# Second cross attention: score products on row tiles, rings of four, a new order on all engines

## What was changed

- The groups are cut the other way: group g is the heads of the 32 rows from 32g, so its score product takes only those rows (a row tile of 32 x 128) and the four tiles stand on different rows of the array. The keys are spread once per sequence, by one mask "own" that is the same for all groups, and not once per group.
- The mask's addend becomes a row-tiled product of a constant 1/32 (part) with the mask rows.
- Scores, minima, sums, probabilities before and after division have four buffers, one for each group; the transposed probabilities have two sets of four; the transpositions use two PSUM banks, g % 2. The value products of a sequence are issued together, and their result shares a bank with two projections.
- GpSimd makes all four divisions. ScalarE copies groups 0 and 2, VectorE groups 1 and 3.
- The order of every engine is written anew as one cyclic step, run also for sequence numbers below 0 and above 63, with what lies outside left out.

```diff
@@ -82,6 +82,17 @@
             step(2 * j + r, r, False)
     for b in range(n - tail, n):
         step(b, b % 2, b == n - 1)
+def over_sequences_and_ends(eng, step, before, after, head=2, tail=6):
+    for b in range(-before, head):
+        step(b, b % 2)
+    with eng.Fori(head // 2, (B - tail) // 2) as j:
+        for r in range(2):
+            step(2 * j + r, r)
+    for b in range(B - tail, B + after):
+        step(b, b % 2)
 def over_fours(eng, step, n, head, tail):
@@ -1830,22 +1840,22 @@
         xT = mem.sbuf("xT", [128, 128])
         qT = mem.sbuf("qT", [128, 2, 128])
         kT = mem.sbuf("kT", [128, 2, CK])
-        kx = mem.sbuf("kx", [128, 2, NU, NG, CK])
+        kx = mem.sbuf("kx", [128, 2, NU, CK])
+        part = mem.sbuf("part", [128, 128], BF16)
         vx = mem.sbuf("vx", [128, 2, NU, 128])
...
+        low = mem.sbuf("low", [128, NG, NU])
+        sums = mem.sbuf("sums", [128, NG, NU])
+        rec = mem.sbuf("rec", [128, NG, NU])
+        pr = mem.sbuf("pr", [128, NG, NU, CK])
+        pn = mem.sbuf("pn", [128, NG, NU, KP])
+        prT = mem.sbuf("prT", [128, 2, NG, NU, 128])
         oT = mem.sbuf("oT", [128, 128])
-        sc = mem.psum("sc", [128, 2, 512])
+        sc = mem.psum("sc", [128, NG, 512])
         tr = mem.psum("tr", [128, 2, 512])
-        po = mem.psum("po", [128, 512])
         pf = mem.psum("pf", [128, 512])
         pm = mem.psum("pm", [128, 512])
-        p_xT, p_v, p_y = pf[:, 256:384], pm[0:CK, 0:128], pm[:, 128:256]
+        p_xT, p_v, p_y, po = pf[:, 256:384], pm[0:CK, 0:128], pm[:, 128:256], pm[:, 256:384]
...
                 def project_v(b, p):
                     if due(b):
                         pe.wait_ge(vx_made, b)
-                    if due(b - 2):
-                        pe.wait_ge(y_added, b - 2)
+                    if due(b - 1):
+                        pe.wait_ge(y_added, b - 1)
...
-                def score(b, p, u):
-                    n = 4 * b + u
-                    if due(n - 1):
-                        pe.wait_ge(exped, n - 1)
+                def score(b, p, half):
+                    n = 4 * b + 2 * half
+                    if due(n - 2):
+                        pe.wait_ge(exped, n - 2)
                     pe.wait_ge(neg_made, b + 1)
                     pe.wait_ge(qk_made, 2 * b + 2)
...
+                    pe.wait_ge(kx_made, b + 1)
+                    for g in (2 * half, 2 * half + 1):
+                        q = slice(32 * g, 32 * g + 32)
+                        pe.matmul(sc[:, g, 0:NU * CK], part[q], neg[q, p].unsqueeze(1).broadcast_to([32, NU, CK]),
+                                  start=True, stop=False, tile_position=(32 * g, 0))
+                    for g in (2 * half, 2 * half + 1):
+                        q = slice(32 * g, 32 * g + 32)
+                        last = pe.matmul(sc[:, g, 0:NU * CK], qT[q, p], kx[q, p].rearrange("p u k -> p (u k)"),
+                                         start=False, stop=True, tile_position=(32 * g, 0))
+                    last.then_inc(scored, 2)
+                def transposes(b, g):
+                    copied = prT_dve if g % 2 else prT_act
+                    pe.wait_ge(pn_made, 4 * b + g + 1)
+                    if due(2 * b + g // 2):
+                        pe.wait_ge(copied, 2 * b + g // 2)
+                    for u in range(NU):
+                        last = pe.transpose(tr[0:KP, g % 2, 128 * u:128 * u + 128], pn[:, g, u], consts.ident[:])
                     last.then_inc(tr_made, 1)
...
+                def values(b, p):
+                    pe.wait_ge(prT_act, 2 * b + 2)
+                    pe.wait_ge(prT_dve, 2 * b + 2)
+                    pe.wait_ge(vx_made, b + 2 if inside(b + 1) else b + 1)
+                    if due(b):
+                        pe.wait_ge(oT_made, b)
+                    for u in range(NU):
+                        for g in range(NG):
+                            q = slice(32 * g, 32 * g + 32)
+                            last = pe.matmul(po[q], vx[0:KP, p, u, q], prT[0:KP, p, g, u],
+                                             start=u == 0, stop=u == NU - 1, tile_position=(0, 32 * g))
                     last.then_inc(pv_made, 1)
                 def project_out(b):
                     pe.wait_ge(oT_made, b + 1)
-                    pe.wait_ge(vx_made, b + 3 if not isinstance(b, int) else min(b + 3, B))
                     pe.matmul(p_y, oT[:], woT[:], start=True, stop=True).then_inc(y_made, 1)
-                def step(b, p, last):
+                def step(b, p):
                     if inside(b + 1):
                         project_v(b + 1, 1 - p)
...
+                    if inside(b):
+                        transposes(b, 2)
+                    if inside(b + 2):
+                        project_qk(b + 2, p)
+                    if inside(b):
+                        transposes(b, 3)
+                    if inside(b + 1):
+                        score(b + 1, 1 - p, 1)
+                    if inside(b):
+                        values(b, p)
+                    if inside(b + 1):
+                        transposes(b + 1, 0)
+                    if inside(b + 3):
+                        transpose_x(b + 3, 1 - p)
+                    if inside(b):
                         project_out(b)
...
+                    if inside(b + 2):
+                        score(b + 2, p, 0)
+                    if inside(b + 1):
+                        transposes(b + 1, 1)
+                pe.wait_ge(ready, 4)
+                over_sequences_and_ends(pe, step, 3, 0)
             @block.vector
             def _(dve):
-                def biases(b, p):
+                def statistics(b, p):
+                    if due(b - 1):
+                        dve.wait_ge(ln.xn_done, b - 1)
+                    dve.bn_stats(ln.stats[:, p], X[:, b]).then_inc(ln.stats_done, 1)
+                def scale_q(b, p):
                     if due(4 * b - 4):
                         dve.wait_ge(scored, 4 * b - 4)
                     dve.tensor_scalar(neg[:, p], allowed[:, b], 0.5, -NEG, ALU.is_lt, ALU.mult).then_inc(neg_made, 1)
                     dve.wait_ge(proj_made, b + 1)
                     dve.tensor_scalar(qT[:, p], pf[:, 0:128], bias[:, 0:1], -DH ** -0.5, ALU.add, ALU.mult)\
                         .then_inc(qk_made, 1)
-                    if due(4 * b - 4):
-                        dve.wait_ge(kx_made, 4 * b - 4)
+                def bias_k(b, p):
+                    if due(b - 1):
+                        dve.wait_ge(kx_made, b - 1)
                     dve.tensor_scalar(kT[:, p], pf[:, 128:128 + CK], bias[:, 1:2], None, ALU.add).then_inc(qk_made, 1)
...
+                def lowest(b, g):
+                    n = 4 * b + g
+                    if due(n - 3):
+                        dve.wait_ge(exped, n - 3)
+                    dve.wait_ge(scored, n - g % 2 + 2)
+                    dve.tensor_reduce(low[:, g], sc[:, g, 0:NU * CK].rearrange("p (u k) -> p u k", u=NU),
                                       AX.X, ALU.min).then_inc(low_found, 1)
...
+                def invert(b, g):
+                    n = 4 * b + g
+                    if due(n - 3):
+                        dve.wait_ge(pn_made, n - 3)
                     dve.wait_ge(exped, n + 1)
...
+                    dve.reciprocal(rec[:, g], sums[:, g]).then_inc(rec_made, 1)
+                def copy_odd(b, p, g):
+                    if due(b - 1):
+                        dve.wait_ge(pv_made, b - 1)
+                    dve.wait_ge(tr_made, 4 * b + g + 1)
+                    dve.tensor_copy(prT[0:KP, p, g].rearrange("p u k -> p (u k)"), tr[0:KP, g % 2]).then_inc(prT_dve, 1)
...
+                    dve.wait_ge(pv_made, b + 1)
+                    dve.tensor_scalar(oT[:], po, valid[:, bass.ds(b, 1)], None, ALU.mult).then_inc(oT_made, 1)
...
+                def step(b, p):
+                    if inside(b):
+                        spread_values(b, p)
+                        lowest(b, 1)
+                    if inside(b - 1):
+                        copy_odd(b - 1, 1 - p, 3)
+                    if inside(b):
+                        invert(b, 0)
+                    if inside(b + 1):
+                        scale_q(b + 1, 1 - p)
+                    if inside(b):
+                        lowest(b, 2)
+                    if inside(b + 1):
+                        bias_k(b + 1, 1 - p)
+                    if inside(b):
+                        lowest(b, 3)
                     if inside(b - 1):
                         copy_out(b - 1)
-                    invert(b, 2)
-                    if inside(b + 3):
-                        norm_statistics(dve, ln, X[:, b + 3], b + 3, 1 - p)
+                    if inside(b):
+                        invert(b, 1)
+                    if inside(b + 5):
+                        statistics(b + 5, 1 - p)
+                    if inside(b):
+                        invert(b, 2)
+                    if inside(b + 5):
```

(78 more changed lines are left out.)

## The program it belongs to

```python
def _L1_xattn_ref(q, k, v, mask, Wq, bq, Wk, bk, Wv, bv, Wo, bo):
    ...
    qh = (q @ Wq.T + bq).reshape(Bsz, Sq, H, D).transpose(0, 2, 1, 3)
    kh = (k @ Wk.T + bk).reshape(Bsz, Skv, H, D).transpose(0, 2, 1, 3)
    vh = (v @ Wv.T + bv).reshape(Bsz, Skv, H, D).transpose(0, 2, 1, 3)
    attn = jnp.einsum('bhqd,bhkd->bhqk', qh, kh) * scale
    ...
    attn = jnp.where(safe[:, None, None, :], attn, -jnp.inf)
    attn = jax.nn.softmax(attn, axis=-1)
    ...
    out = jnp.einsum('bhqk,bhkd->bhqd', attn, vh)
    out = out.transpose(0, 2, 1, 3).reshape(Bsz, Sq, E)
    return out @ Wo.T + bo
...
x = x + _L1_xattn_ref(_layernorm(x, axis=-1), ctx_1024, ctx_1024, mask_BxS2_ik0, ...)
```

## The kernel as it stood

| | us |
|---|---|
| median of 3 runs | 3393.23 (3392.61 to 3394.02) |
| the profiled execution's own time | 3395.16 |
| its span | 3393.4 |
| busy in the span: TensorE (PE) | 3088.2 (91%) |
| VectorE (DVE) | 2434.0 (72%) |
| ScalarE (ACT) | 2315.4 (68%) |
| GpSimd (POOL) | 1453.9 (43%) |

### Its profile

One profiled execution on the slowest core, in us unless ns is written; L12 is line 12 of the kernel. 1 busy time (PEld: TensorE's weight loads), 2 busy tenths in 40 slices (PEclk: granted clock), 3 DMA queues, 4 the chain that ended last, 5 costly groups with the idle time before them and its releaser, 6 DMA issues. The chain is left out here.

```text
span 3393.4 us, 98827 instructions
## 1 busy us (share of the span) xinstructions
PE 3088.2 (91%) x27585; PEld 2273.9 (67%) x27741; DVE 2434.0 (72%) x8135; ACT 2315.4 (68%) x8950; POOL 1453.9 (43%) x2636
## 2 busy tenths in 40 slices
PE   7999997999999999999999968879979999968776
PEld 4555555788888888888888855657746666644444
DVE  6888886677777777777777751136657888868886
ACT  6888886666666666666666643337759999965554
POOL 5777775112222212222222210026647777746775
PEclk9999998999999999999999989989989999989999
DMA  4000001000000000000000002310000000000000
GB/s 147 0 0 0 0 0 58 23 4 5 5 5 5 5 5 5 5 3 5 5 5 4 4 5 81 83 49 18 17 9 7 5 6 5 5 3 7 12 17 14
DMA packets 80369, 54.43 MB, mean 16 GB/s; under 512 B 24801, under 2 KB 74413, under 8 KB 80160
## 3 DMA queue, kind: packets, MB, share of 16 engines
q1 hardware_dynamic: 76192, 45.27, 4.7%
q0 software_dynamic: 4096, 8.16, 0.8%
HBM read 32.67 MB, written 20.97 MB: 16 GB/s over the span
## 5 line engine op out<-in xcount | busy, mean ns | idle before, releaser
L873 DVE COPY b_prT<-b_tr 128x512 f32<-128x512 f32 x512 | 352.1, 688 | 237.8 <-PE b_tr L765 233.6
L1131 ACT ACTIVATE b_pr<-b_sc,b_low 128x205 f32<-128x205 f32 x1024 | 431.0, 431 | 33.9 <-DVE b_low L849 33.9
L461 ACT ACTIVATE a_pr<-a_sc,a_low 128x128 f32<-128x128 f32 x1024 | 360.8, 386 | 12.0 <-DVE a_low L364 7.2
L864 DVE TENSOR_SCALAR b_pn<-b_pr,b_rec 128x205 f32<-128x205 f32 x1024 | 298.8, 334 | 54.8
L1188 POOL TENSOR_TENSOR b_ln_var<-b_ln_mean_var,all_eps 128x1 f32<-128x1 f32 x64 | 12.1, 190 | 757.9 <-DVE b_ln_mean_var L140 757.9
L765 PE MATMUL b_tr<-all_ident,b_pn 128*128 128x128 f32 x2048 | 323.3, 281 | 5.3 <-DVE b_prT L873 3.1
L2108 ACT ACTIVATE f_pr<-f_sc,f_low 128x77 f32<-128x77 f32 x1024 | 320.2, 338 | 10.0 <-DVE f_low L1999 2.8
L500 POOL TENSOR_TENSOR a_pn<-a_pr,a_rec 128x512 f32<-128x512 f32 x256 | 261.2, 1042 | 123.4 <-DVE a_rec L372 106.7
L765 PEld LDWEIGHTS b_tr<-all_ident,b_pn 128*128 128x128 f32 x2048 | 227.5, 141 | 86.9 <-issue 78.8
L849 DVE TENSOR_REDUCE b_low<-b_sc 128x4 f32<-128x820 f32 x256 | 256.3, 1002 | 9.5 <-PE b_sc L753 9.5
L753 PE MATMUL b_sc<-b_kT,b_q 64*128 64x205 f32 x2048 | 247.1, 359 | 0.0
(11 more groups left out here) (302 smaller groups left out, 8494.7 us busy)
## 6 DMA issues: line engine op xcount, KB each, us to landing
scratch_x<-b_zeros SPq DMA_DIRECT2D x12, 512.0 KB, 5.0
e_xr<-scratch_x SPq DMA_DIRECT2D x24, 256.0 KB, 3.0
scratch_y<-e_yr SPq DMA_DIRECT2D x24, 256.0 KB, 2.4
all_X<-in_x SPq DMA_DIRECT2D x8, 512.0 KB, 6.9
e_w<-in_e_w SPq DMA_DIRECT2D x16, 256.0 KB, 3.1
out_x<-all_X SPq DMA_DIRECT2D x8, 512.0 KB, 3.2
w_mask<-in_mask SPq DMA_DIRECT2D x1, 2464.0 KB, 11.1
b_cT<-in_ctxT SPq DMA_DIRECT2D x32, 77.0 KB, 2.0
```

Source lines behind the costliest of these rows:

```text
L461: op = act.activation(pr[:, g, u], sc[:, g, 128 * u:128 * u + 128], ACT.Exp, bias=low[:, g, u:u + 1], scale=-1.0, accum_out=sums[:, g, u:u ...
L864: op = dve.tensor_scalar(pn[:, j % 2, g, 0:KN], pr[:, j % 2, g, 0:KN], rec[:, j % 2, g:g + 1], None, ALU.mult)
L873: dve.tensor_copy(prT[:, j % 2, i].rearrange("p h t q -> p (h t q)"), tr[:]).then_inc(prT_made, 1)
L1131: op = act.activation(pr[:, j % 2, g, 0:KN], sc[:, j % 2, h, KN * i:KN * i + KN], ACT.Exp, bias=low[:, j % 2, g:g + 1], scale=-1.0, accum_ ...
```

## Forecast, written ahead of the run

The prediction took ScalarE as the limit, TensorE close behind; 7.27 us a sequence falls to 6.45 us, 64 times 0.82 us is 52 us less, the ends cost perhaps 3 us: 3393 - 49 = 3344 us, range 3324 to 3366 us.

## Measured

New time over old: 0.982, so faster.

The changed kernel took 3331.99 us (median of 4 runs, 3331.52 to 3333.82), the kernel before 3393.61 us on the same chip: a ratio of 0.982 (95% interval 0.9803 to 0.9837), 61.6 us less.

What follows compares the result with a forecast made beforehand.

Steps and rivals of the forecast that it cites:

- ScalarE is the limit, TensorE close behind it.: Second cross attention before the change: ScalarE, busy 98.3%, sets the 7.27 us a sequence; TensorE's records cover everything.
- 7.15 us: Second cross attention before the change: ScalarE's forecast busy time a sequence.
- Row tiles save about 1.1 us of TensorE.: Score products: two groups side by side take 0.68 us a pair, leaving TensorE some 6.2 of 7.27 us.
- VectorE at 6.1 us, GpSimd at 4.9 us.: Loads a sequence after divisions move to GpSimd, copies to VectorE, and GpSimd sheds three of four key spreads.
- A period of 6.45 us.: Second cross attention: estimated time a sequence, as engines at 6.0 to 6.2 us can't all be kept full.
- The 7.27 us taken for the period before: Second cross attention before the change: time a sequence, from 16 exponentials each, 440 in 200 us.
- The ends: Ends of the second cross attention: deeper pipeline and larger memset cost perhaps 3 us.
- The way to the other side: Second cross attention: GpSimd's division queue and ring waits make 7.6 us a sequence, about 3417 us; slower by over 0.2%: 0.04.
- TensorE's granted clock: Second cross attention: idle time from ring waits could also lower this clock, 1.00 before; no size given.

## Looking back

### Why the prediction was right in its time and wrong in its limit

**The main cause.** The stage was held by TensorE, at 7.30 us a sequence without a gap from start to start, and the change took 1.52 us of products off it: 1.11 us by mask and score products on row tiles, two groups side by side, and 0.41 us by one run of 32 value products in place of four runs of eight. The next limit, ScalarE at 6.95 us, was lowered to 6.0 us by giving two copies to VectorE, and the period ended at 6.30 us, 0.3 us of it ScalarE's wait for the first group's minimum. 64 times 1.00 us, less some 2 to 4 us at the ends of the stage, is the measured 61.6 us. With the changed kernel's score products put back on all rows it took 3366.1 us (34 us given back), with all copies put back on ScalarE 3374.9 us (43 us given back), with its waits set as for rings of two 3381.0 us (49 us given back). These don't add up to 62 us, as each part is worth something only while the others stand.

**"ScalarE is the limit, TensorE close behind it."** This step failed; the order is the other way round. With ScalarE's copies of two groups in the kernel before cut to one column, it took 3394.9 us, a ratio of 1.0, and ScalarE's idle time before exponentials rose from 3.3 to 23.9 us in 200 us. With the score products cut to half their columns besides, it took 3351.2 us, 44 us less. The busy share of 98.3% that the step rested on counts records that run into each other: with all copies put back on ScalarE in the changed kernel it was never idle, a copy held it 0.48 us by the starts where 0.61 us had been recorded before, and the whole sequence needed 6.95 us; before it had 7.30 us. The forecast time survived this miss because the change relieved both engines, and the sum took each one's new load, whichever had been first. The Trainium skill ("ScalarE: Activation LUTs", section "What ACT_TABLE_LOAD costs") says that back-to-back activations overlap by about 93 ns; the trace agrees in kind, with two copies recorded at 1.29 us and the next instruction 0.95 us after the first start. The Trainium skill ("Perfetto Trace Analysis", section "Identifying the Most-Contended Engine") takes occupancy as a fair measure of how close ScalarE is to its limit; here 98.3% was recorded for a need of 6.95 us in 7.30 us, and the measurement decides.

**Two copies of 0.61 us leave ScalarE about 6.0 us.** The result held by two errors that nearly cancel: 7.15 us was 0.20 us too much for the whole, 1.22 us was 0.27 us too much for the copies, and 6.95 - 0.95 is 6.0 us too. That is luck in part.

**Row tiles save about 1.1 us of TensorE.** Right in size: 2.80 us became 1.69 us, and a pair of groups took 0.68 us, as forecast. 0.25 us of it came from the mask products, which the forecast did not name. The Trainium skill ("TensorEngine Tiling (Array Packing)", section "Key Properties") states that different tiles can load weights and multiply in parallel; the trace agrees, with four 32-row instructions in the 0.68 us of two. What the sum left out is the value products' 0.41 us; TensorE's need, 7.30 less 1.52 us, is near 5.8 us and not 6.2 us.

**VectorE at 6.1 us, GpSimd at 4.9 us.** Both too high: VectorE was busy 90.4% of 6.30 us, 5.7 us, and GpSimd 73.0%, 4.6 us. Part of it is that other instructions became shorter as their neighbours on the other engine changed: VectorE's mask rows went from 0.41 to 0.17 us, GpSimd's addition of the bias from 0.69 to 0.45 us. Not all did: VectorE's application of the norm went from 0.51 to 0.56 us.

**A period of 6.45 us.** It was 6.30 us, and this one term is 64 times 0.15 us, 10 of the 12 us between 3344 us and 3332 us. The fullest engine was put at 6.2 us, TensorE, and the margin of 0.25 us over it was a guess; the fullest turned out to be ScalarE at 6.0 us, with 0.3 us of waiting. So the mis-sized terms are TensorE's 6.2 us and, behind it, VectorE's 6.1 us; the guessed margin was near. The 7.27 us taken for the period before, where 7.30 us was measured, is the other 2 us. The ends were put at 3 us and cost some 2 to 4 us.

**The way to the other side**, four divisions queued on GpSimd and engines in fixed orders waiting on each other in a ring, didn't come about in the change. A wait of that kind does show elsewhere: the kernel before with one run of 32 value products in its old order took 3420.1 us, 27 us more, because TensorE waited about 1.0 us a sequence for a division. TensorE's granted clock stayed at 1.00 in the stage.

### What to carry to other kernels

Before moving work off the engine with the highest recorded share, take its load away without giving it to anyone and see whether the time moves: here relief of the engine recorded at 98.3% was worth nothing, and TensorE's time, counted from start to next start, named the limit. Where two engines stand within 5% of each other, as 6.95 and 7.30 us here, plan the relief of both, and count the second limit as the floor of relieving the first. A saving that changes the length of a block may not be had in an order made for short ones: the single run of value products took 1.01 us in place of 1.42 us in both kernels, but in the old order, with its double buffers, the kernel became 27 us slower.

### What the runs showed of the hardware

VectorE's instruction that writes the mask rows (128x77 in bf16, from f32 in SBUF) took 168 ns in the changed kernel and 411 ns before, by the groups by line (changed, then before):

```profile
L1985 DVE TENSOR_SCALAR f_neg<-f_allowed 128x77 bf16 x32 | 5.4, 168 | 0.0
```

```profile
L1976 DVE TENSOR_SCALAR f_neg<-f_allowed 128x77 bf16 x27 | 11.1, 411 | 0.0
```

In the kernel before with half of ScalarE's copies cut to one column, the timeline shows it beside a GpSimd instruction:

```profile
2704.05 0.69 POOL L2148 TENSOR_TENSOR f_kx<-f_kT,w_hsel 128x308 f32<-128x308 f32 x1
...
2704.51 0.30 DVE L1976 TENSOR_SCALAR f_neg<-f_allowed 128x77 bf16 x1
```

and so does that of the kernel with the value products in one run:

```profile
2704.50 0.70 POOL L2145 TENSOR_TENSOR f_kx<-f_kT,w_hsel 128x308 f32<-128x308 f32 x1
...
2704.63 0.63 DVE L1978 TENSOR_SCALAR f_neg<-f_allowed 128x77 bf16 x1
```

Started while GpSimd's instruction runs, it ends 0.06 to 0.07 us after that one's end (2704.81 after 2704.74 us, 2705.26 after 2705.20 us), wherever in it it starts: it lasts as long as the other is in its way. The other direction is seen too: GpSimd's addition of the output bias took 454 ns in the changed kernel, where VectorE makes no division, and 692 ns before, where it began during VectorE's division. The timeline of the kernel before has both, and the other division of the sequence, which had only GpSimd's small instructions for the norm (one element a row) beside it:

```profile
2708.29 0.72 DVE L2018 TENSOR_TENSOR f_pn<-f_pr,f_rec 128x308 f32<-128x308 f32 x1
...
2708.64 0.69 POOL L2160 TENSOR_TENSOR all_X<-all_X,w_bo 128x128 f32 x1
...
2711.72 0.48 DVE L2018 TENSOR_TENSOR f_pn<-f_pr,f_rec 128x308 f32<-128x308 f32 x1
```

The addition gets longer beside the division. The division's 0.72 us in place of 0.48 us are not the addition's doing alone, as GpSimd's spread of the keys runs into it too: with the value products in one run the same division had only key spreads beside it and took 0.72 us as well, and the addition, away from it, took 0.45 us:

```profile
2706.54 1.59 POOL L2145 TENSOR_TENSOR f_kx<-f_kT,w_hsel 128x308 f32<-128x308 f32 x2
...
2706.86 0.72 DVE L2020 TENSOR_TENSOR f_pn<-f_pr,f_rec 128x308 f32<-128x308 f32 x1
...
2708.10 0.45 POOL L2161 TENSOR_TENSOR all_X<-all_X,w_bo 128x128 f32 x1
```

The Trainium skill ("GPSIMD Engine Reference", section "1. Specifications") states that GpSimd's SBUF interfaces are shared with VectorE, with contention where VectorE runs in a 2-port mode or has two SBUF inputs. The division has two SBUF inputs, and its case fits. The mask rows have one, so they would fit in a 2-port mode, and no run here shows their mode. In the new order the mask rows cost VectorE 0.24 us less a sequence, and the bias cost GpSimd 0.24 us less, than the rows of before said; VectorE's application of the norm cost 0.05 us more.
